# q and k of attention placed through DRAM, normalising on POOL, and half of the first feed-forward's additions on ACT and POOL

### What is the reference?

```python
x = x + jnp.tanh(g_xattn[0]) * _L0_xattn_ref(_layernorm(x, axis=-1), ctx_1024, ctx_1024, mask_BxS2_bf0, ...)
x = x + jnp.tanh(g_ffn[0]) * _L0_ffn_ref(_layernorm(x, axis=-1), ...)
x = x + jnp.tanh(g_xattn[1]) * _L1_xattn_ref(_layernorm(x, axis=-1), ctx_1024, ctx_1024, ...)
x = x + jnp.tanh(g_ffn[1]) * _L1_ffn_ref(_layernorm(x, axis=-1), ...)

# both attentions, after the projections to q, k, v
scores = jnp.einsum('bhqd,bhkd->bhqk', Q, K) / scale
attn = jax.nn.softmax(scores, axis=-1)
ctx = jnp.einsum('bhqk,bhkd->bhqd', attn, V)

# _L0_ffn_ref: all 8 experts on every token, the two best are kept
h = jax.nn.gelu(jnp.einsum('nd,edh->enh', xt, w1) + b1[:, None, :], approximate=False)
y = jnp.einsum('enh,ehd->end', h, w2) + b2[:, None, :]
out = jnp.einsum('end,ne,n->nd', y, sel.astype(x.dtype), tok_w)
```

### What does the change do?

In attention, q and k are written as hi and lo into one tile qk, stored to a DRAM buffer with one DMA each (the new `keep`), and loaded from there into q_st and k_st with 6 and 3 DMAs, all from SyncE. POOL's own copies go. The normalisation moves from DVE to POOL, in two instructions over four batches. The maxima are negated by the reduction itself, POOL takes three of four low parts instead of two, and p_f has four buffers for two. In the first feed-forward, batches 2 and 3 of a group are scaled from PSUM by ACT and added by POOL; DVE keeps batches 0 and 1, and the statistics of a group are computed during the next.

```diff
@@ attention @@
-        qk_hi, qk_lo = a.sb("qk_hi", [P, 2, KT, GT], F16), a.sb("qk_lo", [P, 2, KT, GT], F16)
+        qk = a.sb("qk", [P, 2, 2, KT, GT], F16)
-        p_f = a.sb("p_f", [P, 2, 512], F32)
+        p_f = a.sb("p_f", [P, 4, 512], F32)
...
+                def keep(gr, which):
+
+                    h, par = gr
+                    g = 2 * h + par
+                    hold(sp, work_done, FILLS * g + 4 + 2 * which, k.held[0])
+                    sp.dma_start(t["qk"][par, which].rearrange("s c p n -> p (s c) n"),
+                                 qk[:, which].rearrange("p s c n -> p (s c) n")).then_inc(kept[which], 16)
+                    hold(sp, kept[which], 16 * (g + 1), k.held[0])
+
                 def place(gr):
...
-                    for part, src in enumerate((qk_hi, qk_hi, qk_lo)):
-                        for quad in range(QUADS):
-                            for odd in range(2):
-                                sp.dma_start(q_st[par][32 * part + DK * odd:32 * part + DK * odd + DK, :, quad, odd, :],
-                                             src[32 * quad + DK * odd:32 * quad + DK * odd + DK, 0, :, :])\
-                                    .then_inc(placed[par], 16)
-                    sp.wait_ge(work_done, FILLS * g + 6)
-                    for part in () if isinstance(g, int) and g == 0 else (0, 2):
-                        for quad in range(QUADS):
-                            sp.dma_start(k_st[par][32 * part:32 * part + 32, :, quad, :],
-                                         qk_hi[32 * quad:32 * quad + 32, 1, :, :]).then_inc(placed[par], 16)
+                    keep(gr, 0)
+                    hold(sp, st_full, 16 * (g - 1), k.held[0])
+                    for part, s in enumerate((0, 0, 1)):
+                        src = t["qk"][par, 0, s].rearrange("c (q o d) n -> o d (c q) n", q=QUADS, o=2)
+                        for odd in range(2):
+                            row = 32 * part + DK * odd
+                            sp.dma_start(q_st[par][row:row + DK, :, :, odd, :].rearrange("d c q n -> d (c q) n"),
+                                         src[odd]).then_inc(placed[par], 16)
+                    keep(gr, 1)
+                    for part, s in enumerate((0, 1, 0)):
+                        sp.dma_start(k_st[par][32 * part:32 * part + 32].rearrange("d c q n -> d (c q) n"),
+                                     t["qk"][par, 1, s].rearrange("c (q d) n -> d (c q) n", q=QUADS))\
+                            .then_inc(placed[par], 16)
...
@@ attention, POOL @@
-                def place_lo(gr):
...
+                def centre_x(gr):
...
+                    hold(pool, work_full, FILLS * (g - 1) + 2, k.held[2])
+                    some = bass.ds(GB * g, GB)
+                    nc.gpsimd.tensor_tensor(xn[:], k.x[:, some, :], k.stats[:, some, 0:1].to_broadcast([P, GB, D]),
+                                            ALU.subtract).then_inc(centred, 1)
+                    hold(pool, centred, g + 1, k.held[2])
+                    nc.gpsimd.tensor_tensor(xn[:], xn[:], k.rstd[:, some].unsqueeze(2).to_broadcast([P, GB, D]),
+                                            ALU.mult).then_inc(xn_done, 1)
...
                     for s in range(GB):
...
+                        for j in range(1, 4):
+                            staged(low_probs, cur, prev, s, 1, j)
+                            if j == 1 and s == 0 and masked and nxt is not None:
+                                ctx_low(nxt)
+                        if s == 1 and after is not None:
+                            centre_x(after)
...
@@ attention, DVE @@
-                def normalise_x(gr):
...
-                    for j in range(GB):
-                        b = GB * g + j
-                        ins = nc.vector.tensor_scalar(xn[:, j, :], k.x[:, b, :], k.stats[:, b, 0:1],
-                                                      k.rstd[:, bass.ds(b, 1)], ALU.subtract, ALU.mult)
...
-                    nc.vector.tensor_scalar(neg_mx[:, bi % 2, :], mx[:, bi % 2, :], -1.0, None, ALU.mult)\
-                        .then_inc(negated, 1)
+                        nc.vector.tensor_reduce(neg_mx[:, bi % 2, 4 * j:4 * j + 4],
+                                                score[j % 2][:].rearrange("p (i s) -> p i s", i=4), AX, ALU.max,
+                                                negate=True).then_inc(s_max, 1)
...
-                        staged(low_probs, cur, prev, s, 1, 2)
...
@@ ffn0, POOL @@
+                def add_scaled(g, e):
...
+                    nc.gpsimd.tensor_tensor(k.x[:, pair, :], k.x[:, pair, :],
+                                            scaled[:, e % 2, :].rearrange("p (b d) -> p b d", b=2), ALU.add)\
+                        .then_inc(pooled, 1)
...
@@ ffn0, PE, project @@
+                    wait_pos(pe, scaled_done, n - 1)
...
@@ ffn0, ACT @@
+                def scale(g, e):
...
+                    for j in range(2):
+                        ins = nc.scalar.activation(scaled[:, e % 2, j * D:(j + 1) * D], out[e % 2][1][:, j * D:(j + 1) * D],
+                                                   ACT.Copy, scale=k.gate0[:, GB * g + 2 + j, e:e + 1])
+                    ins.then_inc(scaled_done, 1)
...
+                        if e >= 2:
+                            scale(g, e - 2)
...
```

More of the change, by code:

```diff
@@ L274, in attention @@
     ROWS = KROWS + 1 if masked else KROWS
-    NREP = 8 * QUADS + (1 if masked else 0)
-    EXTRA = 2 * QUADS
+    NREP = 9 + (1 if masked else 0)
     FILLS = 8
@@ L309, in attention @@
         work_full, work_hi, work_done = a.sem("work_full"), a.sem("work_hi"), a.sem("work_done")
-        placed, placed_lo = ([a.sem(f"{n}{i}") for i in range(2)] for n in ("placed", "placed_lo"))
-        s_full, s_max, negated = a.sem("s_full"), a.sem("s_max"), a.sem("negated")
+        placed = [a.sem(f"placed{i}") for i in range(2)]
+        kept = [a.sem(f"kept_{n}") for n in ("q", "k")]
+        s_full, s_max, centred = a.sem("s_full"), a.sem("s_max"), a.sem("centred")
         st_full, exp_done, plo_done = a.sem("st_full"), a.sem("exp_done"), [a.sem(f"plo_done{i}") for i in range(2)]
@@ L320, in drive @@
             project((0, 0))
[L321 to L326, removed]
+            both((0, 1), (0, 0), None, (1, 0))
+            with eng.Fori(1, NG // 2 - 1) as h:
+                both((h, 0), (h - 1, 1), (h - 1, 0), (h, 1))
+                both((h, 1), (h, 0), (h - 1, 1), (h + 1, 0))
+            h = NG // 2 - 1
+            both((h, 0), (h - 1, 1), (h - 1, 0), (h, 1))
+            both((h, 1), (h, 0), (h - 1, 1), None)
+            both(None, (h, 1), (h, 0), None)
+            both(None, None, (h, 1), None)
         def back(cur, prev, s, by):
@@ L372, in project, with both @@
                     place(gr)
-                def both(nxt, cur, prev):
+                def both(nxt, cur, prev, after):
                     if nxt is not None:
@@ L381, in _ @@
             def _(pool):
-                def place_lo(gr):
+                pool.wait_ge(step, 6)
+                def centre_x(gr):
                     h, par = gr
                     g = 2 * h + par
[L386 to L392, removed]
+                    hold(pool, work_full, FILLS * (g - 1) + 2, k.held[2])
[5 more added lines that the diff above has]
+                                            ALU.mult).then_inc(xn_done, 1)
                 def low_probs(gr, bi, j):
@@ L398, in low_probs @@
                     pool.wait_ge(exp_done, 4 * n + j + 1)
-                    nc.gpsimd.tensor_tensor(p_lo[:, bi % 2, j, :], p_f[:, j % 2, :], p_hi[:, bi % 2, j, :],
+                    nc.gpsimd.tensor_tensor(p_lo[:, bi % 2, j, :], p_f[:, j, :], p_hi[:, bi % 2, j, :],
                                             ALU.subtract).then_inc(plo_done[1], 1)
@@ L408, in ctx_low, with both @@
                         .then_inc(ctx_done, 1)
-                def both(nxt, cur, prev):
+                def both(nxt, cur, prev, after):
                     for s in range(GB):
[L412 to L417, removed]
+                        for j in range(1, 4):
[4 more added lines that the diff above has]
+                            centre_x(after)
                 def project(gr):
+                    centre_x(gr)
                     if masked:
                         ctx_low(gr)
-                    place_lo(gr)
+                    centre_x((0, 1))
                 drive(nc.gpsimd, project, both)
@@ L477, in scores @@
                     if bi == 0 and banks[0] == 0:
-                        extra = EXTRA if par == 0 else 0
-                        pe.wait_ge(placed[par], 16 * NREP * (h + 1) - 16 * extra)
-                        pe.wait_ge(placed_lo[par], 16 * QUADS * (h + 1) + 16 * extra)
+                        pe.wait_ge(placed[par], 16 * NREP * (h + 1))
                     for j in banks:
@@ L493, in scores_t @@
                     if banks[0] == 0:
-                        pe.wait_ge(negated, n + 1)
+                        pe.wait_ge(s_max, 4 * n + 4)
```

(115 more changed lines are left out.)

15 lines of the change are left out of this document (1 added, 14 removed).

### What did one profiled run look like?

How to read it: one execution, slowest core, us unless ns; L and a number is a source line. 1 busy time by engine, 2 the same in 40 slices (tenths; PEclk the granted TensorE clock), 3 DMA queues, 4 the chain that set the end, 5 groups by cost and what they waited for, 6 DMA issues and landing times. The chain is left out here.

```text
span 1625.6 us, 40917 instructions
## 1 busy us (share of the span) xinstructions
PE 1365.3 (84%) x14068; PEld 1089.1 (67%) x14068; DVE 1088.8 (67%) x2544; ACT 896.5 (55%) x1763; POOL 439.2 (27%) x392
## 2 busy tenths in 40 slices
PE   0578887886899984888888857999799999999997
PEld 0366676675566652676767654666488888888886
DVE  8388798887788883788888776555444444444443
ACT  2266566663444431665666545666466666666664
POOL 5233343330000001232323332760022322322323
PEclk9798899995899996899999857999899999999999
DMA  7222222200800001122222013996677787878872
GB/s 213 60 57 58 55 63 57 57 18 0 257 1 0 0 0 40 41 47 43 53 43 50 9 53 127 325 322 226 225 232 224 227 244 225 231 236 226 245 226 84
DMA packets 112087, 199.07 MB, mean 122 GB/s; under 512 B 23461, under 2 KB 91751, under 8 KB 99944
## 3 DMA queue, kind: packets, MB, share of 16 engines
q1 hardware_dynamic: 93856, 175.28, 35.1%
q0 software_dynamic: 16864, 22.18, 6.8%
q10 hardware_dynamic: 1256, 0.03, 0.1%
HBM read 123.97 MB, written 50.11 MB: 107 GB/s over the span
## 5 line engine op out<-in xcount | busy, mean ns | idle before, releaser
L399 POOL TENSOR_TENSOR att_p_lo<-att_p_f,att_p_hi 128x512 f16<-128x512 f32 x128 | 151.9, 1187 | 376.2 <-ACT att_p_hi L638 375.9
L1644 DVE TENSOR_TENSOR exp_h_lo<-exp_h_f,exp_h_hi 128x256 f16<-128x256 f32 x312 | 129.6, 426 | 166.5 <-ACT exp_h_hi L1597 166.5
L1595 ACT ACTIVATE exp_h_f<-exp_hid,exp_b 128x256 f32<-128x256 f32 x312 | 148.2, 475 | 161.5 <-PE exp_hid L264 129.4
L637 ACT ACTIVATE att_p_f<-att_score_t 128x512 f32<-128x512 f32 x256 | 153.7, 600 | 120.4 <-PE att_score_t L507 109.8
L1514 POOL DMA_INDIRECT out<-exp_y,exp_dest x78 | 121.1, 1553 | 330.4 <-issue 292.7
L714 DVE TENSOR_REDUCE att_mx<-att_score 128x4 f32<-128x512 f32 x256 | 163.8, 682 | 56.4 <-PE att_score L485 56.4
L262 PE MATMUL exp_hid<-exp_xt_hi,exp_w 128*128 128x256 f16 x624 | 171.0, 274 | 2.2 <-DMA exp_w<-w_split 2.2
L263 PE MATMUL exp_hid<-exp_xt_lo,exp_w 128*128 128x256 f16 x624 | 171.0, 274 | 0.0
L264 PE MATMUL exp_hid<-exp_xt_hi,exp_w 128*128 128x256 f16 x624 | 170.9, 274 | 0.0
L262 PE MATMUL exp_out<-exp_w,exp_h_hi 128*128 128x256 f16 x624 | 170.7, 274 | 0.2 <-DVE exp_h_lo L1644 0.2
L263 PE MATMUL exp_out<-exp_w,exp_h_hi 128*128 128x256 f16 x624 | 170.4, 273 | 0.0
(11 more groups left out here) (264 smaller groups left out, 3932.3 us busy)
## 6 DMA issues: line engine op xcount, KB each, us to landing
exp_w<-w_split SPq DMA_DIRECT2D x78, 1024.0 KB, 5.3
disp_raw<-L_w SPq DMA_DIRECT2D x16, 1024.0 KB, 8.4
w_split<-disp_cut SPq DMA_DIRECT2D x16, 1024.0 KB, 5.2
sorted<-ffn_blank SPq DMA_DIRECT2D x1, 10140.0 KB, 33.5
exp_xg<-sorted SPq DMA_DIRECT2D x39, 260.0 KB, 3.6
early_q_st<-att_qk_hi SPq DMA_DIRECT2D x256, 32.0 KB, 2.0
att_k_st<-att_qk_hi SPq DMA_DIRECT2D x112, 64.0 KB, 2.0
keep_x<-x SPq DMA_DIRECT2D x8, 512.0 KB, 9.0
```

Of the source, the lines that this page charges most:

```text
L399: nc.gpsimd.tensor_tensor(p_lo[:, bi % 2, j, :], p_f[:, j % 2, :], p_hi[:, bi % 2, j, :], ALU.subtract).then_inc(plo_done[1], 1)
L637: nc.scalar.activation(p_f[:, j % 2, :], score_t[j % 2][:], ACT.Exp, scale=DK ** -0.5)
L1595: nc.scalar.activation(h_f[:, f % SLOTS, :], hid[f % SLOTS][:, 0:TILE], ACT.Gelu_apprx_tanh, bias=b1[par][:, f:f + 1])
```

### How long did it take before?

| | before |
|---|---|
| time of the profiled execution | 1627.33 us |
| its span | 1625.6 us |
| PE busy | 1365.3 us (84%) |
| DVE busy | 1088.8 us (67%) |
| ACT busy | 896.5 us (55%) |
| POOL busy | 439.2 us (27%) |
| layer 1's scores, first to last maximum | about 643 to 922 us |
| first feed-forward's additions, first to last start | 419.3 to 608.7 us |

### Faster or slower?

The kernel now needs 5.2% less time.

The changed kernel takes 1542.73 us (median of 4 runs, 1540.82 to 1544.36) against 1625.75 us (median of 4 runs) for the kernel before: a ratio of 0.9483, 95% interval 0.9466 to 0.9501. The profiled execution has a span of 1542.6 us, 83.0 us less than before.

What follows compares the result with a forecast made beforehand. The prediction took PE to be held up in attention by waits for q_st and k_st, set by SyncE's issuing. Its terms: 1627 - 68 (waits) - 21 (clock) - 8 (first placements) + 5 (normalising) - 8 (feed-forward) = 1527 us, range 1495 to 1560.

Steps and rivals of the forecast that it cites:

- The 68.2 us of waits for k_st in the groups after the first go: Attention, before the scores: 68.2 of 95.8 us of PE idle is ended by k_st copies and goes with quicker placement.
- PE otherwise works without pause: Attention: PE pauses only at each four-batch group's first score product, waiting for q_st and k_st.
- 21 us come back by the clock: Attention, after each wait: granted clock of 0.76 goes, about 1.5 us per group over 14 groups, 21 us.
- The first placement of each layer gets 4 us quicker: Start of each attention layer: some 4 us saved on each of two first placements, 8 us.
- The round trips were taken as 3 us each: Placement through DRAM: two round trips, estimated at 3 us each, besides 7 us for 11 issues.
- the same misjudged 13 us: Placement of one attention group: some 13 us instead of 23, ending before the next group asks.
- POOL's added work is not the pace: Attention groups: POOL's subtractions and normalising take some 20 us per group of about 29, so POOL does not set the pace.
- The starts lose 5 us to POOL's normalising: Ahead of each layer's first group: slower normalising on POOL gives back about 5 us.
- The first feed-forward gains 8 us: First feed-forward: halving DVE's adds takes DVE off the path, about 1 us per group, 8 us.

### Why was the prediction right in kind and 16 us too hopeful?

The forecast was 1527 us, from 1627, with a range of 1495 to 1560, and the kernel takes 1542.7. The main cause of the gain is the placement of q and k through DRAM: with it alone the kernel before went from 1626.6 to 1554.7 us, 71.9 of the 83.0 us. Before, each group of four batches needed 32 small copies from SyncE, about 22 us of issuing one after the other, and PE waited for the last of them in every group. With two stores to DRAM and nine loads the issuing takes under 5 us. That the number of issues is what costs was shown by loading the same bytes from DRAM in 36 pieces instead of nine: 1673.5 us, 118.8 us more and slower than the kernel before.

Step by step:

- *The 68.2 us of waits for k_st in the groups after the first go.* Right: after the change PE waits for k_st only in the first group of each layer. The premise that PE otherwise works without pause was too strong: the two attention bodies (a body is the stretch from a layer's first scores to its last) had 90.3 us of PE idle before, so 22.1 us of it had other causes.
- *21 us come back by the clock.* Right in size: right behind a wait PE had run 4 us at a granted clock of 0.76, between TensorE's two levels of 1.2 and 2.4 GHz. In the two attention bodies PE's busy time fell by 19.6 us for nearly the same number of recorded matmuls (half a per cent fewer), as the granted clock rose from 0.89 and 0.91 to 0.96 and 0.95. That the clock alone did it is read from the two moving together; no run sets them apart.
- *The first placement of each layer gets 4 us quicker.* Wrong: 25.8 us of waiting there before, 26.5 us after. The round trips were taken as 3 us each. A store of 512 KB took 5.1 us to land and a load of q 4.3 (medians), against 2.0 for the old small copies, and where nothing overlaps them, two stores and their loads cost what the copies had. In the steady groups the same misjudged 13 us (some 18 measured, from the store at 211.98 us to the last load, issued by 225.79 and landed about 4.1 later) do no harm.
- *POOL's added work is not the pace.* This step failed, and it is the largest part of the miss. POOL is busy for only 632 of 1543 us, but its normalising stands in front of low parts that the product with v waits for. PE's idle time in the two attention bodies fell by 52.3 us (90.3 to 38.0), not by the 68.2 us of the waits that went: 15.9 us net came back as other waits. The largest new one is that for POOL's low parts, 13.2 us in the whole span; 4.4 us before the scores have no releaser in the profile, and against them the waits on DVE before the transposes of o fell from 13.7 to 3.0 us. With the normalising back on DVE the wait for POOL's low parts was 0.7 us and the kernel took 1530.9 us, near the forecast; with the third low part back on DVE instead it took 1535.4 us.
- *The starts lose 5 us to POOL's normalising.* Right in size: the stretches before the first scores grew by 2.8 and 1.5 us, and with the normalising back on DVE the first layer's scores start at 70.1 us for 73.1.
- *The first feed-forward gains 8 us.* Under-sized: its stage went from 189.4 to 176.4 us, 13.0 us less, and PE is now busy for 173.9 us of it. The forecast counted about 1 us for each of 8 groups, though a group took 24.0 us with PE busy for 22.6. With the old feed-forward put back the kernel took 1552.1 us, 9.3 more, with an interval of some 7 us to either side.

Recounted with the measured terms: -68.2 - 19.6 + 15.9 in the attention bodies, +4.3 at the starts, -13.0 in the feed-forward and -2.3 between the second attention and the experts of the second feed-forward give -82.9 us, against a forecast of -100. The attention bodies fell short of it by some 17 us and the starts by 7; that the time still lies only 16 us off is in part luck, as the feed-forward gave 5 us and the stretch before the experts 2.3 us that the forecast had not counted.

Beside the new placement, attention's other changes were worth little taken together. With the new placement alone the kernel takes 1554.7 us, and with all of attention's other changes added, still with the old feed-forward, 1552.1, which is within the intervals. That is a sum of gains and a loss: with only the normalising left on DVE, and the new feed-forward, the kernel takes 1530.9 us, 23.8 us below the new placement alone, of which the feed-forward accounts for 9 to 13. So the negation in the reduction, the third low part on POOL and the four buffers of p_f are together worth something; they were not timed apart. With the old placement, though, everything else in the change was worth 34.7 us, more than the feed-forward's share: while the copies set the length of a group, whatever brings the next group's q sooner shortens it. This reading fits the traces (35.8 us for 38.0 in the mean of six groups) and was not tested apart.

The Trainium skill, "DMA: Bandwidth & Descriptors", section "Rules for kernel authors", says to merge many small transfers into one large one. The trace agrees here, for the issuing queue: 32 copies in 22 us before, nine loads in 4.0 us after.

### What carries over to other kernels?

When an engine waits for a group of small transfers, add up the lengths of their issues before looking at bytes or landing times: if they make up most of the wait, a detour through DRAM that needs fewer issues can win in spite of two more trips, as long as other work covers them; at a start with nothing to overlap it wins nothing. An engine that is busy four tenths of the time can still hold up another by what it has queued in front of the awaited piece, and parts of a change that shorten the same loop do not add up, so time each alone and all but each.

### What did the runs show of the hardware?

An issue had its own price by source: a copy from SBUF to SBUF held SyncE's queue for 0.59 us (median), a load from the DRAM buffer into the same tile for 0.43 us, with 0.30 as the least. The copies had 32 KB and the loads 128 KB; loads of 32 KB, in the run with 36 loads a group, took 0.42 us.

A DVE subtraction with both inputs in SBUF grew when POOL had more to do beside it, and a reduction that reads PSUM did not. From the run in which DVE has the third low part back and POOL keeps the normalising (min/median/max ns):

```profile
L720 DVE TENSOR_TENSOR att_p_lo<-att_p_f,att_p_hi x128: 666/691/2055, 84.9 to 843.6; 128x512 f16<-128x512 f32 x128
```

```profile
L712 DVE TENSOR_REDUCE att_neg_mx<-att_score x256: 671/678/693, 73.4 to 837.8; 128x4 bf16<-128x512 f32 x128
```

The subtraction went from 666 ns up to 2055, the reduction stayed at its length. One of the longest, with the POOL instruction beside it (start us, length us):

```profile
124.12 2.05 DVE L720 TENSOR_TENSOR att_p_lo<-att_p_f,att_p_hi 128x512 f16<-128x512 f32 x1
```

```profile
123.72 1.90 POOL L402 TENSOR_TENSOR att_xn<-keep_x,keep_stats 128x1024 f32 x1
```

The ten longest of the 128 subtractions, 2.05 us or more, all lie beside POOL's normalising, and of the 42 with no POOL instruction beside them none took over 0.69 us. The Trainium skill, "SBUF — State Buffer", section "Who interferes with whom", says that a DVE instruction with two SBUF inputs contends with a GpSimd instruction that reads SBUF, and that one with at most one SBUF input outside the two-port modes does not. The trace agrees with both halves: 1389 ns added at the worst to the one, nothing like it for the other.
